# Operand rows of an attention loop interleaved over 48 partitions, and its shift rows written by DMA

## The edit

The row of element d of pair n moves from 8n + d to 6d + n, in both operands, so that each copy writes eight partitions six apart. The operands end after the shift rows, at 51 rows in place of 96. The memsets of the whole of `k_op` and of `q_op` on GpSimd are gone; two small memsets write 3 partitions of 512 zeros and of 512 ones, and two DMAs on ScalarE's queue repeat them into the shift rows of both halves. TensorE waits for these two before its first turn, and so does SyncE's copy for big gains. The transposes of k still write 96 rows (`KT_ROWS`).

```diff
@@ -47,7 +47,8 @@
 SHIFT_ROW = HD * len(Q_PART)
-KROWS = 96
+KROWS = SHIFT_ROW + PARTS
+KT_ROWS = 96
@@ -178,6 +179,7 @@
         k_op = sb("k_op", [KROWS, 2, KV, SEQ], BF16)
+        edge = q_all[64:64 + PARTS, 0, 0:2, :]
         v_op = sb("v_op", [P, 2, TB, KV, 32])
@@ -200,7 +202,7 @@
         qt = sb("qt", [P, PARTS, SEQ], BF16)
-        kt = sb("kt", [KROWS, SEQ], BF16)
+        kt = sb("kt", [KT_ROWS, SEQ], BF16)
         yt = sb("yt", [P, SEQ])
@@ -295,6 +297,8 @@
         loaded_t = sem("loaded_t")
+        edges_set = sem("edges_set")
+        edges_loaded = sem("edges_loaded")
         pool_set = sem("pool_set")
@@ -511,6 +515,7 @@
+                        hold(sp, edges_loaded, 16 * 2)
                         hold(sp, guard_copied, i + 1)
@@ -525,10 +530,10 @@
                         if Q_PART[n] in q_parts:
-                            sp.dma_start(q_op[HD * n:HD * n + HD, 1 - half, :, :], qt[:, Q_PART[n], :]
+                            sp.dma_start(q_op[n:SHIFT_ROW:len(Q_PART), 1 - half, :, :], qt[:, Q_PART[n], :]
                                          ).then_inc(ops_loaded, 16)
                 for n in range(len(Q_PART)):
-                    sp.dma_start(k_op[HD * n:HD * n + HD, 1 - half, :, :],
+                    sp.dma_start(k_op[n:SHIFT_ROW:len(Q_PART), 1 - half, :, :],
                                  kt[32 * K_PART[n]:32 * K_PART[n] + 32, :]).then_inc(ops_loaded, 16)
@@ -604,10 +609,12 @@
+            nc.gpsimd.memset(edge[:, 0, :], 0.0).then_inc(edges_set, 1)
+            nc.gpsimd.memset(edge[:, 1, :], 1.0).then_inc(edges_set, 1)
+            pool.wait_ge(edges_set, 2)
             nc.gpsimd.memset(minus_half[:], -0.5).then_inc(pool_set, 1)
-            nc.gpsimd.memset(k_op[:].rearrange("p a g s -> p (a g s)"), 1.0).then_inc(pool_set, 1)
             nc.gpsimd.memset(v_op[:], 0.0).then_inc(pool_set, 1)
-            pool.wait_ge(pool_set, 3)
+            pool.wait_ge(pool_set, 2)
             nc.gpsimd.memset(v_op[:, :, :, :, HD:HD + 1], 1.0).then_inc(pool_set, 1)
@@ -628,8 +635,6 @@
             x_stats(1, 0, 2 * TB)
-
-            nc.gpsimd.memset(q_op.rearrange("p a g s -> p (a g s)").bitcast(U32), 0).then_inc(pool_set, 1)
@@ -754,7 +759,7 @@
                         "P3": (qt[:, 0:2, :], parts_ps.rearrange("p (c s) -> p c s", c=2)),
-                        "P4": (kt[:], parts_ps[0:KROWS, SEQ:2 * SEQ])}[step]
+                        "P4": (kt[:], parts_ps[0:KT_ROWS, SEQ:2 * SEQ])}[step]
             if step == "P4":
@@ -792,6 +797,11 @@
+            act.wait_ge(edges_set, 2)
+            act.dma_start(q_op[SHIFT_ROW:SHIFT_ROW + PARTS].rearrange("r a h s -> r (a h) s"),
+                          edge[:, 0:1, :].to_broadcast([PARTS, 2 * HEADS, SEQ])).then_inc(edges_loaded, 16)
+            act.dma_start(k_op[SHIFT_ROW:SHIFT_ROW + PARTS].rearrange("r a g s -> r (a g) s"),
+                          edge[:, 1:2, :].to_broadcast([PARTS, 2 * KV, SEQ])).then_inc(edges_loaded, 16)
             iterations(act, body)
@@ -967,7 +977,7 @@
                                 o = (TB + t) * P
-                                last = nc.tensor.transpose(mb[0:KROWS, o:o + P],
+                                last = nc.tensor.transpose(mb[0:KT_ROWS, o:o + P],
                                                            k_parts[:, t, :, :].rearrange("p c k -> p (c k)"),
@@ -1023,6 +1033,7 @@
+            pe.wait_ge(edges_loaded, 16 * 2)
             iterations(pe, body)
@@ -1265,7 +1276,7 @@
             dve.wait_ge(wt_copied, 1)
-            dve.wait_ge(pool_set, 8)
+            dve.wait_ge(pool_set, 6)
             big = gain_is_big(dve)
```

## What the kernel has to compute

```python
qkv = ternary_linear(x, w_qkv)
q, k = rms_norm(q), rms_norm(k)                 # per head of 8 elements
q, k = apply_rotary_emb(q), apply_rotary_emb(k)
q = q * q_gain
scores = einsum('bqhd,bkhd->bhqk', q, repeat(k, 4)) / sqrt(8)   # causal
y = einsum('bhqk,bkhd->bqhd', softmax(scores), repeat(v, 4))
x = x + layernorm(ternary_linear(rms_norm(y), w_proj))
x = x + layernorm(experts(layernorm(x)))
```

## The kernel as it stood

| what | value |
|---|---|
| time, median of 3 | 577.64 us (577.15 to 579.44) |
| the profiled execution | span 576.6 us |
| busy: TensorE, VectorE, GpSimd, ScalarE | 360.9, 325.7, 290.6, 236.4 us |
| chain that ended last, share of `k_op<-kt` DMA | 11% |
| the same, SyncE's queue at L528 and L531 | 5% and 4% |
| DMA from 46 to 64 us, the twelve copies of the first batch | 1056 packets of q1, 0.98 MB; mean 55 GB/s, highest slice 152 GB/s |
| TensorE from 226.0 to 242.4 us, up to the first scores of the next batch | busy 9.42 us; idle the last 5.19 us, from 237.3 us on |
| the first four scores matmuls of a batch, at 242.46 and at 288.93 us | 1.24 us after 5.19 us idle; 0.71 us after 1.63 us idle |
| granted TensorE clock, 242.4 to 271.8 us and 279.5 to 282.5 us | 0.89 and 0.50 of full speed |

### Profiler output for the unedited kernel

How to read it: one execution, slowest core, us unless ns; L and a number is a source line. 1 busy time by engine, 2 the same in 40 slices (tenths; PEclk the granted TensorE clock), 3 DMA queues, 4 the chain that set the end, 5 groups by cost and what they waited for, 6 DMA issues and landing times.

```text
span 576.6 us, 11086 instructions
## 1 busy us (share of the span) xinstructions
PE 360.9 (63%) x2862; PEld 224.7 (39%) x2863; DVE 325.7 (56%) x1060; ACT 236.4 (41%) x350; POOL 290.6 (50%) x510
## 2 busy tenths in 40 slices
PE   0212575787676686687887677869712389998800
PEld 0201332434242343333443333424312389888800
DVE  6672285496197188169359449505255148777630
ACT  0001464474365455456356446448300136544400
POOL 8110263446456465554474554546533116777774
PEclk9999998798798797889689879679865589999965
DMA  7903104003302401500510510420002556666100
GB/s 252 293 0 45 25 1 58 13 2 46 62 1 32 76 1 21 84 1 7 61 38 0 63 43 1 53 54 1 21 18 81 158 184 200 220 212 209 34 25 11
DMA packets 28481, 39.01 MB, mean 68 GB/s; under 512 B 3722, under 2 KB 18819, under 8 KB 28432
## 3 DMA queue, kind: packets, MB, share of 16 engines
q1 hardware_dynamic: 23200, 28.22, 22.4%
q0 software_dynamic: 2784, 6.33, 3.3%
q10 hardware_dynamic: 2448, 3.94, 2.1%
HBM read 13.00 MB, written 7.84 MB: 36 GB/s over the span
## 4 chain that ended last, share of the span: by engine, by line
DVE 31%; PE 19%; issue 14%; DMA 13%; SPq 9%; POOL 7%; POOLq 2%; ACT 2%; ACTq 1%; DVEq 1%
DMA k_op<-kt 11%; PE ps L904 5%; SPq L528 5%; SPq L531 4%; PE ps L924 3%; PE ps L956 3%; POOL out L578 2%; POOL q_all L553 2%; PE ps L820 2%; DVE swp L1372 2%; DVE rs_t L1399 2%; DVE zstat L1452 2%; PE ps L833 2%; DVE qkv L1382 1%; DVE ss L1377 1%
## 5 line engine op out<-in xcount | busy, mean ns | idle before, releaser
L782 ACT ACTIVATE probs<-ps 128x1280 f32<-128x1280 f32 x128 | 155.7, 1240 | 121.8 <-PE ps L904 121.5
L649 POOL TENSOR_SCALAR_AFFINE_SELECT probs<-probs 128x384 f32<-128x384 f32 (+1 forms) x256 | 110.7, 460 | 135.5 <-ACT probs L782 135.3
L904 PE MATMUL ps<-q_all,k_op 96*128 96x512 bf16 (+3 forms) x512 | 105.4, 339 | 47.5 <-DMA k_op<-kt 38.1
L904 PEld LDWEIGHTS ps<-q_all,k_op 96*128 96x128 bf16 x512 | 46.0, 107 | 142.2 <-issue 65.6
L924 PE MATMUL ps<-probs,v_op 128*32 128x512 f32 (+3 forms) x1024 | 98.2, 481 | 4.6 <-POOL probs L649 4.6
L727 ACT ACTIVATE x_all<-ps,b_t 128x128 f32<-128x128 f32 x156 | 42.1, 394 | 68.8 <-PE ps L820 65.8
L761 DVE COPY qkv<-ps 128x384 f32<-128x384 f32 x16 | 8.9, 558 | 85.3 <-PE ps L956 69.8
L578 POOL DMA_INDIRECT out<-q_all,ids x39 | 41.7, 1069 | 20.9 <-issue 10.0
L820 PE MATMUL ps<-q_all,w_tile 128*128 128x128 f32 x312 | 41.1, 293 | 8.9 <-DVE q_all L1112 6.9
L820 PEld LDWEIGHTS ps<-q_all,w_tile 128*128 128x128 f32 x312 | 39.0, 206 | 10.9 <-issue 7.3
L692 POOL DMA_INDIRECT rows_by_expert<-row_out,slot x32 | 31.8, 994 | 15.9 <-issue 9.2
(11 more groups left out here) (177 smaller groups left out, 564.3 us busy)
## 6 DMA issues: line engine op xcount, KB each, us to landing
w_tile<-w SPq DMA_DIRECT2D x26, 256.0 KB, 2.4
q_all<-qt SPq DMA_DIRECT2D x48, 128.0 KB
probs<-rows_by_expert SPq DMA_DIRECT2D x39, 129.0 KB, 2.2
w_tile<-w ACTq DMA_DIRECT2D x13, 256.0 KB, 3.0
w<-in_L_ffn_W SPq DMA_DIRECT2D x1, 2048.0 KB, 12.7
k_op<-kt SPq DMA_DIRECT2D x48, 32.0 KB
table<-in_tables SPq DMA_DIRECT2D x1, 815.0 KB
out<-q_all,ids POOLq DMA_INDIRECT x39
```

The lines of the kernel that those rows point to most:

```text
L649: nc.gpsimd.affine_select(out=v, in_=v, compare_op=ALU.is_ge, fill=0.0, base=0, pattern=[[0, blocks], [1, P]], channel_multiplier=-1).then ...
L782: nc.scalar.activation(probs[:, h % (2 * REP), :], ps[:, s0:s0 + SCORES], ACT.Exp).then_inc(exp_done, 1)
L904: last = nc.tensor.matmul(ps[:, at0:at0 + SEQ - P * j], k_op[:, half, h // REP, P * j:P * j + P], q_op[:, half, h, P * j:SEQ], start=True, ...
```

## Timing with the edit

Run time went up by 3.4%.

| kernel | time, median | ratio to before, 95% interval | profiled span, and its mean granted clock |
|---|---|---|---|
| before | 578.54 us (577.15 to 581.25, 4 runs) | 1 | 576.6 us, 0.864 |
| changed | 600.33 us (594.18 to 603.81, 4 runs) | 1.0339 (1.0268 to 1.041) | 601.2 us, 0.770 |

The account below looks back on a forecast made before the run. The prediction took TensorE's waits for slow operand copies at batch turns, plus a startup chain held by a memset, as the bound; 6 + 26 + 2 + 6 = 40 us, from 577.6 to 538 us, range 527 to 555.

Parts of the forecast that it names:

- The copies are held because they write eight neighbouring partitions: Batch turn, q and k operand copies: with partitions six apart, over 130 GB/s instead of 55, last landing some 7 us earlier.
- TensorE's waits of 26 us in the later batches and 6 us in the prologue close: TensorE's waits for the last copy: six later ones, 26.1 us together, close; the prologue's 12.0 us loses about 6.
- Matmuls over 51 rows last as long as over 96: Scores matmuls in the attention loop: cutting contraction rows from 96 to 51 was taken to leave their duration unchanged.
- About 2 us come back with a higher clock: Four matmuls after each wait: 1.24 us, against 0.71 after a short wait; about 2 us more may return.
- The startup gives 6 us: Startup: without the q_all memset VectorE's chain is 6.5 us shorter; broadcast DMAs may cost 0.5 to 1 us.
- The strongest way to slower: 1 KB packets hold the copies, and broadcasts delay first loads and scores, say 10 us: 581 us; slower given 0.02.

## Afterwards

### Why the prediction was wrong

The main cause of the measured outcome: the scores matmuls over 51 contraction rows in place of 96 keep TensorE at its 1.2 GHz level for long stretches of the attention loop. The mean granted clock there (100 to 400 us) fell from 0.86 to 0.70 and TensorE's busy time in the whole kernel grew from 360.9 to 445.4 us. Cutting the rows alone, in the kernel before, made it 602.5 us (578.0 before); interleaving the copies alone, with 96 rows, made it 541.4 us; both, with the old startup, made it 598.7 us. Why the clock follows the rows stays open.

- **"The copies are held because they write eight neighbouring partitions": right.** Six apart, the same 0.98 MB moved at 105 to 177 GB/s for 6 us of a later batch's copies, not at 50 to 89 as before, and the last copy of the first batch landed 1.96 us after its issue began, not 7.92. The partitions written were all that was changed in the kernel of 541.4 us. (Two readings behind this step were off and changed nothing: 55 GB/s was the mean of an 18 us window with empty slices in it, and the last copy was issued at 232.95 us, not at 232.22.) The Trainium skill, in "SBUF — State Buffer", section "Door 1: The DMA port swizzle", says that DMA bandwidth depends on how many of 16 ports the partitions reach, four neighbours sharing one. An estimate from its formula: eight neighbours reach two ports, and eight partitions six apart reach six or seven. The trace agrees with the direction, by a factor of about two in the rate.
- **"TensorE's waits of 26 us in the later batches and 6 us in the prologue close": right.** They went from 38.1 us in seven waits to 5.9 us in one. Interleaved copies alone brought 36.6 us, where the terms for them were 6 + 26 + 2 = 34.
- **"Matmuls over 51 rows last as long as over 96": the step that failed.** At either clock they do: the shortest and longest scores matmuls took 218 and 634 ns over 96 rows, 215 and 631 ns over 51. But the clock itself went with the rows. From 140 to 160 us TensorE was busy without a gap and was granted 0.50; the median scores matmul went from 326 to 386 ns, and the value matmuls, whose shapes didn't change, from 98.2 to 130.2 us in all. This turned a gain of 36.6 us into a loss of about 20: on the fast copies the missing rows cost 57 us (598.7 against 541.4), and all that the early landing gave was eaten, since TensorE, not the DMA, then set the pace (45% of the chain, 19% before). The Trainium skill, in "TensorE: Matmul & The Clock Gate", section "What's actually happening", says that the default state is throttled and that activity releases the throttle, by how busy TensorE has been. The traces show that busy time in the profile isn't enough to read this from: full and at half clock from 140 to 160 us with 51 rows, full and at full clock from 390 to 400 us with 96. Where that differs from the page, the measurement decides.
- **Zeros count as rows.** With 96 rows of which 32 were zeros in both operands the kernel took 544.8 us; without those 32 rows, over 64, it took 585.5 us. The prediction took it without a reason that fewer rows change nothing; padding that adds nothing to the result can still set the time.
- **"About 2 us come back with a higher clock": right in direction, its size not told apart.** With interleaved copies and 96 rows four runs had mean clocks of 0.870 to 0.887, where the kernel before had 0.848 to 0.862 in seven runs on the same chip, and TensorE's busy time fell from 360.9 to 356.6 us. How much of the 36.6 us came from this wasn't separated from the waits.
- **"The startup gives 6 us": over-sized.** The held-up VectorE operation did fall from 6.84 to 0.18 us. But the weights that this chain needs landed 7.57 us after their issue began at 3.10 us, and VectorE's chain took them up at 10.69 us, against 6.74 before. Net 6.66 - 3.95 = 2.7 us, and that is how much earlier its later step on x_all came (17.93 us, not 20.65). The two broadcast DMAs that write the shift rows, 126 packets on ScalarE's queue, run at that time; that they are what delayed the weights fits the times but wasn't tried alone.
- **The strongest way to slower** that was named (packets hold the copies, broadcasts delay the loads by 10 us) is not what happened: the copies weren't held by their packets, the weights came 3.95 us late and not 10, less than the memset gave back, and the time went where no rival had been looked for.

The view of this startup in the changed kernel, in order of time (start, us, what; the first row is the wait for the weights, L1216 the operation that the memset had held up):

```profile
3.10 7.57 DMA probs<-in_L_attn_w_proj
10.69 0.37 DVE w_bf L1206
...
13.06 0.18 DVE w_scb L1216
...
17.93 0.48 DVE x_all L1246
```

### What to carry to other kernels

Before contraction rows that hold only zeros are cut from matmuls, look at the granted clock of the stretch: here 45 rows of padding, free in every duration at a given clock, held the clock up, and with fast copies cutting them cost 57 us of 541. Put the layout of a small copy's partitions (six apart, not side by side) and the shape of the matmul that reads it into separate changes, and time each; together one hid the other. And when an engine that was 63% busy loses its waits, ask whether its own speed will stay: the faster copies were worth 36.6 us with 96 rows, and with 51 rows, at the lower clock, too little to tell (602.5 and 598.7 us).

### What the runs showed of the hardware that had not been expected

- The granted clock in the attention loop was 0.70 and 0.72 with 51 rows in the scores matmuls (fast and slow copies), 0.78 with 64, 0.88 with 96, 0.89 with 128, and 0.89 with 96 of which 32 were zeros in both operands. In all these kernels the other matmuls were the same. The kernels' times and the durations of unchanged matmuls follow it; the reason stays open.
- The recorded clock can stand at 1.00 while the durations show half speed. From 54 to 100 us the changed kernel's record says 1.00, while the four scores matmuls at 54.51 us took 1.24 us, as at half clock, and TensorE needed 40.09 us for 192 matmuls there, where the kernel before needed 25.29 us for as many (record 0.95). From 104.42 and from 107.46 us four scores matmuls still took 1.25 us under a record of 1.00. So the mean of 0.770 and the loop's 0.70 flatter the changed kernel.
- A GpSimd memset over 96 partitions held a VectorE operation on 6 columns for 6.84 us in the kernel before, which takes 0.18 without it. It depends on the VectorE operation. In the kernel whose 32 padding rows were set to zeros the memset runs later (start, us, what):

```profile
12.32 6.92 POOL L634 MEMSET q_all<- 96x8192 uint32 x1
...
14.61 0.56 DVE L1229 TENSOR_TENSOR w_bf<-probs,w_t 128x384 bf16<-128x384 f32 x1
15.20 4.25 DVE L1231 CAST probs<-w_bf 128x384 f32<-128x384 bf16 x1
```

  The VectorE operations with two inputs took 0.56 us under it, as they do elsewhere. The cast after them, with one input, takes 0.36 us in the kernel before and was held here for 4.25 us, until the memset ended. The Trainium skill, in "SBUF — State Buffer", section "Terms", lists a port pair that VectorE and GpSimd share and lock, the loser being blocked for the whole instruction. The rows agree for operations with one input.
